# Laying the queries of two linear-attention layers out image by image

### Which function is being tuned?

```python
qkv = _conv(x, w_qkv)                                   # 1x1
agg = _conv(_conv(qkv, w_dw, groups=C3), w_pw, groups=3 * DIM)   # 5x5 depthwise, grouped 1x1
qkv = jnp.concatenate([qkv, agg], axis=1)
qkv = qkv.reshape(B, -1, 3 * DIM, S)
q, k, v = jnp.split(qkv, 3, axis=2)
q = jax.nn.relu(q)
k = jax.nn.relu(k)
v = jnp.concatenate([v, jnp.ones_like(v[:, :, :1])], axis=2)
vk = jnp.einsum('bhds,bhes->bhde', v, k)
out = jnp.einsum('bhde,bhes->bhds', vk, q)
out = out[:, :, :-1] / (out[:, :, -1:] + EPS)
y = _conv(out.reshape(B, -1, H, W), w_proj)
```

### What does the change do?

The queries are stored image by image: each copy out of PSUM reads its 512 columns (64 positions of eight images, image fastest) with a stride of eight and writes eight runs of 64 neighbouring floats. The query products then take 128 neighbouring floats as their stationary tile. All sixteen copies of queries (two layers, two halves, four tiles each) are changed alike; no instruction is added or removed.

```diff
+        def query_rows(i, s):
+
+            return qT[:, i].rearrange("p (b n) -> p b n", b=B)[:, :, s * (SEG // B):(s + 1) * (SEG // B)]
+
+        def by_image(p):
+
+            return p[:].rearrange("p (n b) -> p b n", b=B)
+
...
+                        t = HALF * b + h
                         for s in range(2):
                             n = P + heads
-                            ins = pe.matmul(p[:, s * n:(s + 1) * n], tile_tokens(qT[:, s], HALF * b + h),
+                            ins = pe.matmul(p[:, s * n:(s + 1) * n], qT[:, s, t * P:(t + 1) * P],
                                             M[layer][:, b, s], start=True, stop=True)
...
-                    empties(copy(qT[:, 0, s * SEG:(s + 1) * SEG], ps(key)[:], relu=True), key)
+                    empties(copy(query_rows(0, s), by_image(ps(key)), relu=True), key)
...
-                        dst = qT[:, 1] if c == 0 else cm[:, c - 1]
-                        empties(copy(dst[:, s * SEG:(s + 1) * SEG], ps(key)[:], relu=c < 2), key)
+                        if c == 0:
+                            empties(copy(query_rows(1, s), by_image(ps(key)), relu=True), key)
+                        else:
+                            empties(copy(cm[:, c - 1, s * SEG:(s + 1) * SEG], ps(key)[:], relu=c < 2), key)
```

### What does the profiler show before the change?

How to read it: one execution, slowest core, us unless ns; L and a number is a source line. 1 busy time by engine, 2 the same in 40 slices (tenths; PEclk the granted TensorE clock), 3 DMA queues, 4 the chain that set the end, 5 groups by cost and what they waited for, 6 DMA issues and landing times.

```text
span 587.5 us, 9212 instructions
## 1 busy us (share of the span) xinstructions
PE 549.6 (94%) x3538; PEld 489.2 (83%) x3538; DVE 342.0 (58%) x875; ACT 220.7 (38%) x453; POOL 158.7 (27%) x121
## 2 busy tenths in 40 slices
PE   4999999999999999979978877999979999999996
PEld 2799999985999999946867656899967788888896
DVE  6937743556457724675575896035667555555553
ACT  1750005024510023246575576731566123322212
POOL 2407757200058707206412553320100000000000
PEclk9999999999999999999995987999999999999999
DMA  9100021000000023020000000000000000000002
GB/s 308 33 15 2 1 85 52 1 1 0 2 1 1 1 77 120 19 73 2 0 1 1 1 1 2 0 1 1 1 2 0 2 1 1 1 1 1 1 1 73
DMA packets 9050, 12.99 MB, mean 22 GB/s; under 512 B 2688, under 2 KB 6912, under 8 KB 8752
## 3 DMA queue, kind: packets, MB, share of 16 engines
q1 hardware_dynamic: 7248, 11.48, 6.0%
q10 hardware_dynamic: 1696, 0.72, 0.4%
q0 software_dynamic: 64, 0.20, 0.1%
HBM read 11.35 MB, written 1.05 MB: 21 GB/s over the span
## 4 chain that ended last, share of the span: by engine, by line
PE 86%; DVE 7%; ACT 5%; issue 1%; DMA 1%; ACTq 0%; DVEq 0%
PE bank L594 18%; PE bank L946 10%; PE bank L685 7%; PE bank L687 7%; PE bank L686 7%; PE bank L656 5%; PE bank L557 4%; PE bank L563 3%; PE bank L886 3%; PE bank L631 2%; PE bank L920 2%; PE bank L541 2%; PE bank L607 2%; DVE X_tm L1596 2%; PE bank L582 2%
## 5 line engine op out<-in xcount | busy, mean ns | idle before, releaser
L422 POOL TENSOR_TENSOR ring<-band,pw 128x640 f32<-128x640 f32 x54 | 85.0, 1600 | 117.7 <-PE bank L594 100.4
L594 PE MATMUL bank<-ring,G 128*128 128x128 f32 x960 | 107.5, 275 | 0.0
L594 PEld LDWEIGHTS bank<-ring,G 128*128 128x128 f32 x960 | 107.4, 192 | 0.0
L1234 ACT ACTIVATE sil<-bank,b 128x512 f32<-128x512 f32 x64 | 43.7, 688 | 84.5 <-PE bank L687 84.4
L1713 DVE SCALAR_TENSOR_TENSOR act<-bank,b,sil 128x512 f32<-128x512 f32 x64 | 47.5, 750 | 33.9 <-ACT sil L1234 33.9
L422 DVE TENSOR_TENSOR ring<-band,pw 128x640 f32<-128x640 f32 x42 | 58.5, 1427 | 12.5 <-PE bank L594 12.5
L946 PEld LDWEIGHTS bank<-W,act 128*128 128x128 f32 x512 | 60.8, 192 | 2.6 <-issue 0.5
L946 PE MATMUL bank<-W,act 128*128 128x128 f32 x512 | 61.0, 275 | 0.0
L685 PE MATMUL bank<-xl,W1h 128*128 128x512 f32 x128 | 53.1, 415 | 0.0
L1723 DVE SCALAR_TENSOR_TENSOR X_tm<-bank,routing,X_tm 128x128 f32<-128x128 f32 x128 | 36.0, 345 | 28.0 <-PE bank L946 28.0
L686 PE MATMUL bank<-xh,W1l 128*128 128x512 f32 x128 | 50.6, 395 | 0.0
(11 more groups left out here) (229 smaller groups left out, 972.7 us busy)
## 6 DMA issues: line engine op xcount, KB each, us to landing
W1r<-in_W SPq DMA_DIRECT2D x8, 256.0 KB, 2.8
band<-in_band SPq DMA_DIRECT2D x4, 480.0 KB, 7.9
band<-in_band SPq DMA_DIRECT2D x1, 1920.0 KB, 7.8
W<-in_W SPq DMA_DIRECT2D x1, 1024.0 KB, 4.9
out<-fin SPq DMA_DIRECT2D x4, 256.0 KB, 2.2
x_in<-in_x ACTq DMA_DIRECT2D x2, 256.0 KB, 4.1
x_in<-in_x SPq DMA_DIRECT2D x2, 256.0 KB, 3.7
betw<-in_betw SPq DMA_DIRECT2D x1, 512.0 KB, 3.6
```

Source lines behind the costliest of these rows:

```text
L422: return eng.tensor_tensor(ring[:, (layer * NG + g) % RING].rearrange("p k (c w) -> p k c w", c=GC), band[:, g].unsqueeze(2).to_broadcast( ...
L594: ins = pe.matmul(p[:, i * P:(i + 1) * P], G[:, g, kh * B:kh * B + P], ring[:, (layer * NG + g) % RING, kh], start=(kh == 0), stop=(kh == ...
L1234: empties(act.activation(sil[:, n % 2, f], ps(key)[:], ACT.Silu, bias=b1[:, e, f:f + 1]), key)
```

### How fast was the old version?

| | |
|---|---|
| median of three runs | 589.29 us (589.21 to 594.03) |
| profiled execution, span | 587.5 us |
| PE busy | 549.6 us (94%) |
| PEld (weight loads) busy | 489.2 us (83%) |
| DVE, ACT, POOL busy | 342.0, 220.7, 158.7 us |
| chain that ended last | PE 86%, DVE 7%, ACT 5% |
| L656, query products | 128 passes, 32.6 us busy, 5% of the chain |

### Faster or slower?

New time over old: 0.9755, so faster.

The kernel after takes 574.97 us (median of four runs, 574.75 to 576.67), against 589.25 us (588.95 to 594.03) for the kernel before, four runs too: a ratio of 0.9755 with a 95% interval of 0.9715 to 0.9794. That is 14.3 us less, where 11.7 us less was predicted.

A forecast was written before the change was run, and what follows sets the result against it. The prediction took TensorE to bound the query products, at 2.35 us an image, through strided weight loads. From 589.3 us it took 12.0 us saved and added 0.3 us for copies: 577.6 us, range 574.5 to 581.5 us.

The forecast's parts named there:

- the strided weight load of the query products: Products of the queries with M: a load of 334 ns at stride eight, against 191 ns from neighbouring floats, explains 239 ns a pass.
- The pace it would reach: Query products with neighbouring floats: 118 and 125 ns a pass, so 1.39 and 1.44 us an image for TensorE.
- VectorE's loop: Two sums, two divisions and a reciprocal an image, about 1.3 us in layer 0 and 1.5 us in layer 1.
- a stall of the transposes that wait for divisions: Transposes of image b-2 wait for divisions following the sums of image b-1; 1.5 and 1.6 us an image allowed.
- filling and draining: Query products of both layers, eight images each: 0.8 us taken off the savings of 6.8 and 6.0 us.
- The second size: the copies: Sixteen query copies reading PSUM with a stride: about 1.1 us each, 8 us more in all, 0.3 us kept on the chain.
- The strongest way to the other side: Form of the product causes the 334 ns: nothing saved, copies stall the G and KVt banks, about 591 us; no chance of its own.
- The sum: Whole kernel: 589.3 - 12.0 + 0.3 = 577.6 us; faster by over 1% given 0.93.

### Why was the prediction right, and where its sizes were off?

**The cause is the strided weight load of the query products.** Each query product (queries times `M`) took 128 positions of one image as its stationary tile, the operand that TensorE loads ahead of a pass, with a stride of eight floats. Reading 128 neighbouring floats instead brought the weight load from 334 to 190 ns and the pace in layer 0 from 239 to 116 ns a pass. With that read alone put into the kernel before, and its copies left as they were, the two layers' stretches (the query products and transposes of eight images) took 11.54 and 11.95 us, against 11.54 and 11.94 us with the whole change and 19.13 and 19.18 us before. With the new copies alone, the products still reading with a stride of eight, the kernel took 589.03 us, against 588.78 us before. The prediction named this cause.

**The pace it would reach was right.** The forecast scaled the pace of another product whose stationary tile was already neighbouring (112 ns a pass with 129 columns) to 118 and 125 ns; measured were 116 and 122 ns.

**The step that was mis-sized: VectorE's loop.** The prediction held that TensorE would be free after 1.39 and 1.44 us an image (layer 0 and layer 1), and that VectorE's sums, divisions and reciprocal, with a stall of the transposes that wait for divisions, would then set 1.5 and 1.6 us. Measured were 0.93 + 0.44 = 1.37 us and 0.98 + 0.44 = 1.42 us an image, in an unbroken run of TensorE's pieces: VectorE set none of it in steady state. Against the forecast that is 1.0 us less over the eight images of layer 0 and 1.4 us less in layer 1; filling and draining, put at 0.8 us, cost about 0.5. So 12.0 us of forecast gain became 14.8 us. The timeline of VectorE in layer 1 of the kernel after (start us, us, engine line op) shows why:

```profile
229.38 0.38 DVE L1375 TENSOR_SCALAR den<-bank 128x32 f32<-128x32 f32 x2
229.68 0.75 DVE L1383 TENSOR_TENSOR o_tm<-bank,rden 128x256 f32<-128x256 f32 x2
230.34 0.54 DVE L1394 RECIPROCAL rden<-den 128x64 f32<-128x64 f32 x1
230.80 0.38 DVE L1375 TENSOR_SCALAR den<-bank 128x32 f32<-128x32 f32 x2
```

The durations add to 0.38 + 0.75 + 0.54 = 1.67 us, yet the next image's sums start 230.80 - 229.38 = 1.42 us after this one's: each instruction starts 0.08 to 0.09 us before the one ahead of it has ended. The slow product had also kept the two sums of an image apart, because VectorE waited for each half; before, the sums had waited 15.1 us in all for the query products, after it is 2.3 us. There the two sums appear as one run of 0.38 us.

The forecast had taken this loop at about 1.5 us in layer 1 and 1.3 in layer 0. Its reading was wrong in another way as well: its rows give those figures only with one sum of an image and not the two that it names, with which they add to 1.67 and 1.43 us. The overlap that it did not count then more than made up for the sum, which was luck. By its own figures VectorE would not have held layer 0 back (1.3 against 1.39 us); the 1.5 us there came from the stall alone. In steady state the chain shows no such stall in either layer.

Layer 1 has little room left: VectorE's starts come at TensorE's 1.42 us and the loop has no gap, so TensorE alone made faster there would gain little; that was not tried. In layer 0 the loop has a gap of 0.24 us an image, in which VectorE waits for TensorE:

```profile
113.74 0.11 DVE L1375 TENSOR_SCALAR den<-bank 128x16 f32<-128x16 f32 x1
...
114.10 0.17 DVE L1375 TENSOR_SCALAR den<-bank 128x16 f32<-128x16 f32 x1 [0.24 <-PE bank L665]
114.19 0.74 DVE L1383 TENSOR_TENSOR o_tm<-bank,rden 128x256 f32<-128x256 f32 x2
...
114.85 0.34 DVE L1394 RECIPROCAL rden<-den 128x32 f32<-128x32 f32 x1
115.11 0.11 DVE L1375 TENSOR_SCALAR den<-bank 128x16 f32<-128x16 f32 x1
```

**The second size: the copies.** A copy that reads PSUM with a stride of eight was put at 1.1 us, by a strided write of another tile to SBUF (831 ns for 384 floats), and 0.3 us of the extra was kept on the chain. Measured: 598 and 692 ns, against 597 and 692 before, so nothing. The row it leaned on strides on the writing side; these copies write runs of 64 neighbouring floats. That this is what tells them apart was not tried.

**The strongest way to the other side** was that the 334 ns came from the form of the product. Kernels that differ in the stride of this operand alone rule it out: the same form took 190 or 196 ns with a stride of one or two floats and 328 ns with four.

**The sum.** Forecast 12.0 us less and 0.3 more; the profiles show 14.83 us less in the two stretches, 0.86 us less ahead of the change and 1.08 us more at the end, 14.6 us between the spans. The medians show 14.3 us. Both mis-sized terms erred towards a slower kernel, which is why the measured 574.97 us lies near the lower end of the range (574.5 us) and not in its middle.

### What carries over to other kernels?

In the profile, divide a piece of the chain by its passes and compare it with a product of nearly as many columns whose stationary tile is neighbouring: 239 against 112 ns, at 136 and 129 columns, pointed at the strided weight load at once. The fewer the columns of a product, the more such a load costs it. Where a copy already stands between a transposed result and a product, let the copy do the reordering: sixteen of them here took on a stride of eight on their PSUM side for no time, and the products that read their result sped up twofold. And size the loop of a second engine by the starts of its instructions in the timeline, not by the sum of their durations (1.42 against 1.67 us here), before letting it cap a gain, and count every instruction of the loop.

### What did the runs show of the hardware?

- A stationary fp32 tile read with a stride costs by a step: 190, 196, 328 and 334 ns for a weight load at a stride of 1, 2, 4 and 8 floats. The Trainium skill, SBUF — State Buffer, in the note on SBUF cachelines of its section on the DMA port swizzle, states lines of 16 bytes, with two hits a line wanted for full bandwidth. The runs are in line with two hits: at a stride of two floats, two lie in 16 bytes and the pace is 119 ns; at four, one does and it is 234 ns. The same note says that fp32 can stride four for free; the measurement says otherwise for a weight load, where a stride of exactly four floats already cost 328 of the 334 ns.
- The price does not show in transposes. In the kernel before, the groups by line and form from 85 to 104 us have `A` read with a stride of sixteen floats and `cm` with eight, and their loads take 194 and 192 ns; the chain shows their 48 and 32 passes in 5.41 and 3.57 us, 113 and 112 ns each:

```profile
L607 PEld LDWEIGHTS bank<-ident,A 128*128 128x128 f32 x48 | 5.5, 194 | 0.0
...
L619 PEld LDWEIGHTS bank<-ident,cm 128*128 128x128 f32 x32 | 3.7, 192 | 0.0
```

  A transpose of neighbouring floats has a load of 140 ns in the same trace (line 582), so the stride does lengthen it, but the pace hides nearly all of that (5.24 us for 48 passes, 109 ns each). Why a transpose pays so much less than an ordinary product was not tried.
- More columns hide most of it. In the kernel before, the key and value products (line 563) have 256 columns and a stationary tile with a stride of eight floats: weight loads of 336 ns, and 7.65 / 32 = 239 ns a pass, the pace of the query products with 136 columns. Products of 256 columns with neighbouring floats (line 753, weight loads of 190 ns) take 1.73 / 8 = 216 ns:

```profile
24.71 7.65 PE bank L563 x32
...
271.56 1.73 PE bank L753 x8
```

  The strided load so sets a floor of some 239 ns under a pass. It costs 123 ns a pass where the columns need 116, and 23 ns where they need 216; by an estimate from these paces (0.84 ns a column) a product of some 280 columns would hide it, which was not tried.
- A PSUM read with a stride of eight floats costs ScalarE and VectorE nothing in a copy of 512 floats that writes runs of 64 (597 to 598 ns, 692 to 692 ns).
